# Second expert layer: norms taken tile by tile inside the attention steps, tokens routed in batches of 8 and 8 tiles, and the row tables built by VectorE and ScalarE

## The chip, the cores and the metric

The kernel runs on one core of a Trainium2 chip. The metric is the device time of one execution in microseconds (us). Three runs of the kernel before gave 407.81, 408.29 and 408.53 us; the median is 408.29 us.

## The reference, cut to what matters

Two layers follow one another, each an attention and an expert network, over 32 sequences of 64 tokens with 128 features. The change lies between the second attention and the second expert network:

```python
x = x + L1_attention(layernorm(x), ctx, ctx, mask, ...)   # 16 heads, softmax over 64 keys, output projection Wo
x = x + L1_experts(layernorm(x), router_w, w1, w2)        # 8 experts, each token takes its 2 best
...
# L1_experts: logits = x @ router_w.T; p = softmax(logits); the two largest p are normalised to sum to 1;
# y_e = gelu(x @ w1[e]) @ w2[e]; result = sum over the two chosen experts of share * y_e
```

So each token's layernorm must be there before its router logits, and every token's choice must be known before the rows of the tokens can be gathered by expert.

## The kernel before, in words

The 2048 tokens are 16 tiles of 128 (NT), and 4 tiles are a group (GT, NG). Every engine has its own program, written out by hand; semaphores order them. An engine works through its program in order, so a wait holds everything behind it on that engine.

**Attention (the loop over n).** The second attention runs in 32 units of half a tile of tokens (NS), all heads of a half at a time. In step n TensorE (PE) makes the scores of unit n + 2, transposes the probabilities of unit n (`turn_probs`), multiplies the values of unit n - 1 (`values`), transposes the heads of unit n - 2 (`turn_heads`, L1462), and on every second step transposes a finished tile (`turn_values`, L1468) or multiplies it by Wo (`outputs`). VectorE (DVE) follows in `attend(n)` (L1024 to L1057): the row maximum of the scores (L1030), the reciprocal of the denominators of unit n - 4 (L1035), the difference to the maximum (L1043), the division of the heads (L1049), and on odd n `add_heads` (L1018), which adds a finished tile to the residual X. ScalarE (ACT) takes the exponential and copies PSUM results. A tile is added to X some nine steps after its scores. PE runs to n = 37 and DVE to n = 39, since the last tiles come late.

**The norms of the second expert network.** Table `early_norms` (L1020) lets DVE do the statistics of whole groups at n = 32, 34, 38 and 39 (`norm_stats`, L788 and L791: four statistics and four aggregates) and the scaling of groups 0 and 1 at n = 36 and 37 (`norm_apply`, L805); groups 2 and 3 are scaled after the loop. Between the two GpSimd (POOL) computes 1/sqrt(variance + eps) of a group of four (L545, L547).

**Filler.** `keep_busy` is a matmul of 128x512 whose result nobody reads. `KEEP_AT` (L40) puts one ahead of steps 2, 3, 5, 6 and of steps 33 to 36.

**Routing.** After the loop PE transposes groups 0 and 1 (`turn_group`, L1296), makes their logits (16 small matmuls each with two parts), then does the same for group 2 and for group 3. DVE's `logit_differences` and `route` (L914 to L962) pick the two experts of each token, in two batches: tiles 0 to 11, then tiles 12 to 15.

**Row tables.** From the choices DVE computes, for each of the 2 x 2048 (token, expert) pairs, the place in a list sorted by expert. A one-hot product on PE turns this round into the row of each place: `one_lo` (32 tables of 128x128, which place within a tile), `one_hi` (which tile of the list) and `row_hi`, that is `one_hi` times the tile's number (part 0, done by POOL, L586) and `one_hi` times the offset of the partition (part 1, two DVE instructions, L1134 and L1135). PE starts when both are there, and takes `one_lo` in four batches of eight (L1137), 16 matmuls each. The sum becomes indices (L1142 to L1152), and POOL begins to gather rows (L582), 39 tiles of them, followed by the expert matmuls and a scatter. SP stores the normed rows for that gather, group by group, as they come.

Of the kernel before, what the change touches and what calls it, by code (L numbers as in the profile page):

```python
# [38 lines left out]
EW = ET + 1  # L39
KEEP_AT = {2: 1, 3: 1, 5: 1, 6: 1, 33: 1, 34: 1, 35: 1, 36: 1}  # L40
NW = 4
# [33 lines left out]
def build(nc, x_t, c_t, c_T, mask, w0, b0, dft, inv, ident, dcsel, gate0, up0, upb0, down0, downb0,  # L75
# [3 lines left out]
    with ctx:  # L79
# [3 lines left out]
        def sem(name):  # L83
            return ctx.enter_context(nc.semaphore(name))
# [111 lines left out]
        def normed_by(r, g):  # L196
            return NORMS.index((r, g)) + 1
# [71 lines left out]
        one_hi_ready = sem("one_hi_ready")  # L269
        row_hi_ready = sem("row_hi_ready")  # L270
        ones_ready = sem("ones_ready")
# [90 lines left out]
        spec_b, kv_b, q_b, att_b = bank[0:2], bank[2:4], bank[4], bank[5:7]  # L362
        turn_b = {(r, g): bank[g % 2] if r == 2 else bank[7] for r in range(PT) for g in range(NG)}
        turn_b[0, 1], turn_b[1, 3] = bank[6], bank[5]
# [3 lines left out]
        s_b, prbT_b, o_b, ot_b, y_b = [bank[4], bank[6]], bank[0:2], bank[2:4], bank[7], bank[5]  # L368
        NS = 2 * NT
        QUERY, KEY = 0, 1  # L370
        rank_b, rows_b = bank[6], bank[4]
# [112 lines left out]
        def _(pool):  # L484
# [94 lines left out]
            def fetch(i):  # L579
                if i >= NX:  # L580
# [3 lines left out]

            pool.wait_ge(one_hi_ready, 1)
            nc.gpsimd.tensor_tensor(row_hi[:, :, 0], one_hi, tile_s[:, :].unsqueeze(2).to_broadcast([P, NC, EW]),  # L586
                                    ALU.mult).then_inc(row_hi_ready, 1)
            pool.wait_ge(normed_stored, 16 * NG)
# [11 lines left out]
        def _(act):  # L600
# [16 lines left out]
            def exp_logits(k, lo, hi):  # L617
                act.wait_ge(ldif_ready, k + 1)
                nc.scalar.activation(lexp[:, lo:hi, :], ldif[:, lo:hi, :], ACT.Exp).then_inc(lexp_ready, 1)

            act.wait_ge(zeros_ready, 1)
# [97 lines left out]
            def copy_oT(t):  # L719
                act.wait_ge(oT_ready, t + 1)  # L720
                if t >= 2:
                    act.wait_ge(y_ready, t - 1)
                copy(oT[:, t % 2], y_b[:, 0:P]).then_inc(oT_copied, 1)

            for n in range(NS + 6):
# [12 lines left out]
                if n == 4:  # L738
                    copy_whole(NG + 3, y_b)
                if n >= 7 and n % 2 == 1:  # L740
                    copy_oT((n - 7) // 2)

            for g in range(NG):
                copy_turned(2, g)
            exp_logits(2, 0, NT - GT)
            exp_logits(3, NT - GT, NT)
            nc.scalar.activation(table_s[:, 1:2], table_s[:, 0:1], ACT.Gelu)

            def copy_exT(i):
# [21 lines left out]
        def _(dve):  # L771
# [242 lines left out]
            def add_heads(t):  # L1014
                dve.wait_ge(y_ready, t + 1)
                if t % GT == 0:
                    dve.wait_ge(crow_added, t // GT + 1)
                nc.vector.tensor_tensor(X[:, t, :], X[:, t, :], y_b[:, P:P + D], ALU.add).then_inc(y_added, 1)  # L1018

            early_norms = {  # L1020
                NS: (norm_stats, 0), NS + 2: (norm_stats, 1), NS + 4: (norm_apply, 0), NS + 5: (norm_apply, 1),
                NS + 6: (norm_stats, 2), NS + 7: (norm_stats, 3)}

            def attend(n):  # L1024
# [26 lines left out]
                if n >= 9 and n % 2 == 1:  # L1051
                    add_heads((n - 9) // 2)
                if n in early_norms:
                    work, g = early_norms[n]
                    if work is norm_stats:
                        dve.wait_ge(y_added, min(NT, (g + 1) * GT))
                    work(3, g)  # L1057

# [11 lines left out]
            norm_apply(2, NG - 1)  # L1070
            for n in range(3, NS + 8):
                attend(n)


            for g in range(2, NG):
                norm_apply(3, g)
            for k, lo, hi in ((2, 0, NT - GT), (3, NT - GT, NT)):
                logit_differences(k, 1, lo, hi)
                route(k, 0.0, lo, hi)

# [49 lines left out]
            step(ts(spot_hi[:, :], spot_hi[:, :], 1.0, None, ALU.add))  # L1130
            settle()
            tt(one_hi, row(ord_s[:, 0:EW], NC), col(spot_hi[:, :], EW), ALU.is_equal).then_inc(one_hi_ready, 1)
            dve.wait_ge(one_hi_ready, 1)
            ts(row_hi[:, 0:NT, 1], one_hi[:, 0:NT], nth_s[:, 0:1], None, ALU.mult)  # L1134
            ts(row_hi[:, NT:NC, 1], one_hi[:, NT:NC], nth_s[:, 1:2], None, ALU.mult).then_inc(row_hi_ready, 1)  # L1135
            for n in range(0, NC, 8):
                tt(one_lo[:, n:n + 8], row(ord_s[:, :], 8), col(spot_lo[:, n:n + 8], P), ALU.is_equal).then_inc(ones_ready, 1)  # L1137
# [47 lines left out]
        def _(pe):  # L1185
# [96 lines left out]
            def turn_group(r, g):  # L1282
# [8 lines left out]
                if (r, g) == (1, 3):  # L1291
                    pe.wait_ge(group_added, NG)
                if r == 2 and g >= 2:
                    pe.wait_ge(xT_ready, n - 1)
                for t in range(GT):
# [3 lines left out]
            def logits(f, r, g):  # L1299
                pe.wait_ge(ld[f"gate{f}"], 16)  # L1300
                pe.wait_ge(xT_ready, r * NG + g + 1 if f else (g // HG + 1) * HG)
                for j in range(g * GT, (g + 1) * GT):
                    last = mm((last_logit_b if (f, g) == (1, 3) else logit_b[f])[:, j * NE:(j + 1) * NE], xT[:, j * P:(j + 1) * P], gate_s[f][:, :])
                if g == NG - 1 or g == (NG - 2 if f else HG - 1):
                    last.then_inc(logits_ready[f], 1)
# [158 lines left out]
            def turn_values(t):  # L1464
                pe.wait_ge(o_ready, 2 * t + 2)
                if t >= 1:
                    pe.wait_ge(y_added, t)
                nc.tensor.transpose(y_b[:, 0:P], osb[:, t % 2].rearrange("p f j h d -> p (f j h d)"),  # L1468
                                    id_s[:, :]).then_inc(oT_ready, 1)

            def outputs(t):
                pe.wait_ge(oT_copied, t + 1)
                mm(y_b[:, P:P + D], oT[:, t % 2], wo_s[:, :]).then_inc(y_ready, 1)

            pe.wait_ge(hid_ready, UNITS)
            for n in range(NS + 6):
                if n in KEEP_AT:
# [24 lines left out]

            turn_group(2, 0)
            turn_group(2, 1)
            logits(1, 2, 0)
            logits(1, 2, 1)
            for g in range(2, NG):
                turn_group(2, g)
                logits(1, 2, g)

# [135 lines left out]
```

## Time and profile before

| | |
|---|---|
| median of the runs | 408.29 us (407.81 to 408.53) |
| the profiled execution, its own time | 407.57 us |
| its span, first to last instruction | 405.8 us |
| PE busy | 331.4 us (82%) |
| DVE busy | 232.1 us (57%) |
| ACT busy | 176.3 us (43%) |
| POOL busy | 137.6 us (34%) |

The span is what the trace covers; the time is some 1.8 us longer, for what lies around it. Times of single instructions below are from the start of the span. "L788" is line 788 of the kernel. A busy PE is not PE at its peak: matmuls overlap one another, and the profile models their ends. A releaser behind an arrow is the instruction whose end freed the one shown.

### The profile page before, as it was taken

The page shows a single profiled execution, that of the slowest core. Times are in us where ns is not written, and L with a number is a line of the kernel's source. Part 1 is how long each engine was busy: PE and PEld are TensorE (multiplying, and loading weights), DVE is VectorE, ACT ScalarE, POOL GpSimd, SP SyncE. Part 2 cuts the span into 40 slices and gives each one's busy share as a digit, 9 for nine tenths or more (in the row PEclk, how much of TensorE's full clock was granted, in tenths as well). Part 3 has the DMA queues.
Part 4 walks back from the last instruction along what each step waited for, and adds up shares of the span by engine and source line. Part 5 has one row for each costly group of instructions (what it writes and reads, how often), then busy time and mean ns, then how long its engine had stood idle before and what let it go on. Part 6 is the DMA issues. An engine that isn't in the chain of part 4 may idle for free.

```text
span 405.8 us, 8114 instructions
## 1 busy us (share of the span) xinstructions
PE 331.4 (82%) x2737; PEld 241.0 (59%) x2737; DVE 232.1 (57%) x704; ACT 176.3 (43%) x350; POOL 137.6 (34%) x170
## 2 busy tenths in 40 slices
PE   1998989889999999999999998711798887888710
PEld 1656557457666676664566665611498877777710
DVE  2737699497744624377677778589433333323206
ACT  8345423532484364445777773210044333333205
POOL 4111020120644521411200002202477777777730
PEclk9999999999999999999999999655699999999965
DMA  7910000000121332567333200200011111111236
GB/s 216 374 27 2 0 0 2 1 2 0 40 78 33 102 102 77 165 203 219 92 93 91 71 2 27 78 1 0 22 53 53 49 50 50 47 51 43 53 76 240
DMA packets 27177, 29.25 MB, mean 72 GB/s; under 512 B 4961, under 2 KB 21543, under 8 KB 26754
## 3 DMA queue, kind: packets, MB, share of 16 engines
q1 hardware_dynamic: 24642, 24.08, 19.3%
q0 software_dynamic: 2496, 4.66, 4.3%
q8 instruction: 23, 0.38, 0.4%
q14 instruction: 16, 0.13, 0.1%
HBM read 21.38 MB, written 7.80 MB: 72 GB/s over the span
## 4 chain that ended last, share of the span: by engine, by line
PE 26%; DVE 10%; issue 9%; POOL 8%; DMA 5%; ACT 1%; POOLq 0%; SPq 0%; DVEq 0%; ACTq 0%
PE bank L1187 18%; POOL arena L582 6%; PE bank L1444 5%; POOL expert_out L596 2%; DMA expert_out<-arena,to_i 2%; PE bank L1462 2%; DMA arena<-normed,from_i 2%; DVE shared L1137 1%; DMA shared<-expert_out 1%; PE bank L1296 1%; DVE X L1176 1%; DVE X L1181 1%; DVE shared L1134 1%; DVE stats L788 1%; DVE CT L805 0%
## 5 line engine op out<-in xcount | busy, mean ns | idle before, releaser
L602 ACT ACTIVATE arena<-bank 128x128 f32<-128x128 f32 (+1 forms) x71 | 23.1, 352 | 86.5 <-PE bank L1531 58.3
L545 POOL TENSOR_SCALAR veps<-mv 128x4 f32<-128x4 f32 x16 | 4.0, 252 | 151.2 <-DVE mv L791 151.0
L582 POOL DMA_INDIRECT arena<-normed,from_i x39 | 38.6, 989 | 19.6 <-issue 11.0
L596 POOL DMA_INDIRECT expert_out<-arena,to_i x39 | 39.3, 1008 | 11.9 <-issue 10.4
L1187 PE MATMUL bank<-arena 128*128 128x128 f32 x312 | 41.5, 276 | 0.0
L1187 PE MATMUL bank<-w_s,arena 128*128 x312 | 41.2, 275 | 0.0
L1187 PE MATMUL bank<-W,spec 128*128 128x128 f32 (+1 forms) x128 | 38.3, 443 | 1.8 <-ACT arena L602 1.8
L1171 DVE COPY arena<-bank 128x128 f32<-128x128 f32 x39 | 11.4, 291 | 48.4 <-DMA expert_out<-arena,to_i 35.3
L1187 PEld LDWEIGHTS bank<-w_s,arena 128*128 128x128 f32 x312 | 38.0, 192 | 0.1
L1187 PEld LDWEIGHTS bank<-arena 128*128 128x128 f32 x312 | 37.8, 191 | 0.0
L1187 PE MATMUL bank<-xT,up_s 128*128 128x512 f32 x72 | 37.7, 605 | 0.0
L762 ACT ACTIVATE arena<-bank 128x512 f32<-128x512 f32 x39 | 23.3, 597 | 24.7 <-PE bank L1187 24.7
L1158 DVE COPY arena<-w_s 128x512 f32 x39 | 21.0, 538 | 19.0 <-issue 12.1
L602 ACT ACTIVATE Ct<-bank 128x128 f32<-128x128 f32 (+1 forms) x80 | 28.2, 403 | 6.7 <-PE bank L1468 4.7
L1187 PEld LDWEIGHTS bank<-down_s,w_s 128*128 128x128 f32 x192 | 24.9, 192 | 7.6 <-issue 5.5
L730 ACT ACTIVATE qkv<-spec 128x512 f32<-128x512 f32 x32 | 20.2, 632 | 18.9 <-DVE spec L1043 18.9
L1187 PEld LDWEIGHTS bank<-W,spec 128*128 128x128 f32 x128 | 19.8, 198 | 11.6 <-issue 10.8
L1187 PE MATMUL bank<-down_s,w_s 128*128 128x128 f32 x192 | 25.8, 277 | 0.4 <-DVE w_s L969 0.4
L1531 PE MATMUL bank<-id_s,arena 128*128 128x128 f32 x39 | 12.1, 311 | 15.9 <-DMA arena<-normed,from_i 15.3
L1030 DVE TENSOR_REDUCE smax<-bank 128x8 f32<-128x512 f32 x32 | 21.8, 682 | 4.5 <-PE bank L1187 4.4
L688 ACT ACTIVATE w_s<-bank,upb_s 128x512 f32<-128x512 f32 x24 | 16.5, 687 | 17.3 <-PE bank L1187 17.2
L969 DVE TENSOR_TENSOR w_s<-w_s,bank 128x512 f32<-128x512 f32 x20 | 13.4, 678 | 16.4 <-ACT w_s L688 16.4
(204 smaller groups left out, 639.8 us busy)
## 6 DMA issues: line engine op xcount, KB each, us to landing
w_s<-in_w SPq DMA_DIRECT2D x2, 1024.0 KB, 5.4
shared<-expert_out SPq DMA_DIRECT2D x8, 256.0 KB, 5.1
stack<-w_s SPq DMA_DIRECT2D x8, 192.0 KB, 2.7
shared<-stack SPq DMA_DIRECT2D x16, 96.0 KB
stack<-arena SPq DMA_DIRECT2D x8, 192.0 KB, 4.6
arena<-stack SPq DMA_DIRECT2D x16, 96.0 KB
w_s<-in_w SPq DMA_DIRECT2D x2, 768.0 KB, 8.4
X<-in_x_t SPq DMA_DIRECT2D x4, 256.0 KB, 6.9
```

The lines of the kernel that those rows point to most:

```text
L582: nc.gpsimd.indirect_dma_start(ex[:, i % NX], None, normed[:, :], bass.IndirectOffsetOnAxis(ap=from_i[:, i:i + 1], axis=0)).then_inc(ex_lo ...
L596: nc.gpsimd.indirect_dma_start(expert_out[:, :], bass.IndirectOffsetOnAxis(ap=to_i[:, i:i + 1], axis=0), ey[:, i % 4], None, bounds_check= ...
L602: return nc.scalar.activation(dst, src, ACT.Copy)
L688: nc.scalar.activation(hid_at(i), up_b[i % 2][:, :], ACT.Silu, bias=upb0_s[:, e:e + 1]).then_inc(hid_ready, 1)
L730: nc.scalar.activation(prb[:, n % 2, :], sdif[:, n % 2].rearrange("p a k -> p (a k)"), ACT.Exp, scale=-SCALE).then_inc(prb_ready, 1)
L762: nc.scalar.activation(ehT[:, i % 2], eup_b[i % 2][:, :], ACT.Gelu).then_inc(eh_ready, 1)
L969: nc.vector.tensor_tensor(hid_at(i), hid_at(i), spread_b[k % 2][:, :], ALU.mult).then_inc(scaled_ready, 1)
L1030: step(nc.vector.tensor_reduce(smax[:, n % 2, :], sv, AX.X, ALU.max))
L1158: nc.vector.tensor_copy(w1_now[:, i % NW], w1_s[:, expert, :, :].rearrange("p k h -> p (k h)")).then_inc(w1_taken, 1)
L1187: return nc.tensor.matmul(dst, lhsT, rhs, start=start, stop=stop, **kw)
L1444: last = nc.tensor.transpose(prbT_b[n % 2][:, j * P:(j + 1) * P], prb[:, n % 2, j * P:(j + 1) * P], id_s[:, :])
L1531: nc.tensor.transpose(ext_b[i % 2][:, 0:P], ex[:, i % NX], id_s[:, :]).then_inc(exT_ready, 1)
```

## The change

- `early_norms` goes. Each tile has its statistics on DVE in the odd step after its `add_heads` (from n = 11), its aggregate in the next even step, and tiles 0 to 7 are scaled one at a time at n = 20, 22, 24, 26, 28, 29, 30 and 31. DVE's loop ends at n = 35, PE's at n = 33; what the steps after that held is written out behind the loop.
- `KEEP_AT` loses steps 33 to 36; four filler matmuls stand between the transposes and the logits of the tail.
- The last tile is transposed into another bank (`y_at`), so that it need not wait for the tile before it. The transposes of the last layer get banks of their own.
- The routing batches are tiles 0 to 7 and tiles 8 to 15. The scaling of group 3 stands between the first batch's differences and its `route`.
- Tables: part 0 of `row_hi` moves from POOL to DVE; part 1 moves from DVE to ACT; the last 8 of the 32 `one_lo` tables move from DVE to ACT, which makes them as relu(1 - |place - ordinal|) in eight instructions of 128x128 and one of 128x1024.

```diff
+LO_DVE = 24
-KEEP_AT = {2: 1, 3: 1, 5: 1, 6: 1, 33: 1, 34: 1, 35: 1, 36: 1}
+KEEP_AT = {2: 1, 3: 1, 5: 1, 6: 1}
...
-        turn_b = {(r, g): bank[g % 2] if r == 2 else bank[7] for r in range(PT) for g in range(NG)}
+        turn_b = {(r, g): bank[7] for r in range(2) for g in range(NG)}
+        turn_b[2, 0], turn_b[2, 1], turn_b[2, 2], turn_b[2, 3] = bank[4], bank[6], bank[0], bank[1]
...
+        y_at = [y_b[:, 0:2 * P]] * (NT - 1) + [ot_b[:, P:3 * P]]
...
-            pool.wait_ge(one_hi_ready, 1)
-            nc.gpsimd.tensor_tensor(row_hi[:, :, 0], one_hi, tile_s[:, :].unsqueeze(2).to_broadcast([P, NC, EW]),
-                                    ALU.mult).then_inc(row_hi_ready, 1)
             pool.wait_ge(normed_stored, 16 * NG)
...
+            def distance(n):
+                nc.scalar.activation(one_lo[:, n, :], ord_s[:, :], ACT.Abs, scale=-1.0, bias=spot_lo[:, n:n + 1]).then_inc(distances, 1)
...
+                if n == NS + 2:
+                    copy_turned(2, 0)
...
-            for g in range(NG):
-                copy_turned(2, g)
-            exp_logits(2, 0, NT - GT)
-            exp_logits(3, NT - GT, NT)
+            copy_turned(2, 1)
+            copy_turned(2, 2)
+            exp_logits(2, 0, NT // 2)
+            copy_turned(2, 3)
+            exp_logits(3, NT // 2, NT)
             nc.scalar.activation(table_s[:, 1:2], table_s[:, 0:1], ACT.Gelu)
+            act.wait_ge(ld["tables"], 16 * 5)
+            act.wait_ge(spot_lo_ready, 1)
+            for n in range(LO_DVE, LO_DVE + 4):
+                distance(n)
+            act.wait_ge(one_hi_ready, 1)
+            for c in range(TOP):
+                last = nc.scalar.activation(row_hi[:, c * NT:(c + 1) * NT, 1], one_hi[:, c * NT:(c + 1) * NT], ACT.Copy,
+                                            scale=nth_s[:, c:c + 1])
+            last.then_inc(nth_hi_ready, 1)
+            for n in range(LO_DVE + 4, NC):
+                distance(n)
+            act.wait_ge(distances, NC - LO_DVE)
+            nc.scalar.activation(one_lo[:, LO_DVE:NC], one_lo[:, LO_DVE:NC], ACT.Relu, scale=-1.0,
+                                 bias=all1[:, 0:1]).then_inc(last_ones_ready, 1)
...
+            apply_at = {20: 0, 22: 1, 24: 2, 26: 3, 28: 4, 29: 5, 30: 6, 31: 7}
...
+                if n in apply_at:
+                    tile_apply(apply_at[n])
+                if n >= 11 and n % 2 == 1:
+                    tile_stats((n - 11) // 2)
+                if n >= 12 and n % 2 == 0:
+                    tile_moments((n - 12) // 2)
...
-            for n in range(3, NS + 8):
+            for n in range(3, NS + 4):
                 attend(n)
-            for g in range(2, NG):
-                norm_apply(3, g)
-            for k, lo, hi in ((2, 0, NT - GT), (3, NT - GT, NT)):
-                logit_differences(k, 1, lo, hi)
-                route(k, 0.0, lo, hi)
+            norm_apply(3, 2)
+            add_heads(NT - 2)
+            tile_stats(NT - 3)
+            add_heads(NT - 1)
+            tile_stats(NT - 2)
+            tile_stats(NT - 1)
+            for t in range(NT - GT, NT):
+                tile_moments(t)
+            logit_differences(2, 1, 0, NT // 2)
+            norm_apply(3, 3)
+            route(2, 0.0, 0, NT // 2)
+            logit_differences(3, 1, NT // 2, NT)
+            route(3, 0.0, NT // 2, NT)
...
+            nc.vector.nop().then_inc(spot_lo_ready, 1)
             tt(one_hi, row(ord_s[:, 0:EW], NC), col(spot_hi[:, :], EW), ALU.is_equal).then_inc(one_hi_ready, 1)
+            tt(one_lo[:, 0:8], row(ord_s[:, :], 8), col(spot_lo[:, 0:8], P), ALU.is_equal).then_inc(ones_ready, 1)
             dve.wait_ge(one_hi_ready, 1)
-            ts(row_hi[:, 0:NT, 1], one_hi[:, 0:NT], nth_s[:, 0:1], None, ALU.mult)
-            ts(row_hi[:, NT:NC, 1], one_hi[:, NT:NC], nth_s[:, 1:2], None, ALU.mult).then_inc(row_hi_ready, 1)
-            for n in range(0, NC, 8):
+            tt(row_hi[:, :, 0], one_hi, col(tile_s[:, :], EW), ALU.mult).then_inc(tile_hi_ready, 1)
+            for n in range(8, LO_DVE, 8):
                 tt(one_lo[:, n:n + 8], row(ord_s[:, :], 8), col(spot_lo[:, n:n + 8], P), ALU.is_equal).then_inc(ones_ready, 1)
...
-            for n in range(NS + 6):
+            for n in range(NS + 2):
...
             turn_group(2, 0)
+            turn_values(NT - 2)
+            turn_values(NT - 1)
+            outputs(NT - 2)
             turn_group(2, 1)
+            outputs(NT - 1)
+            keep_busy(prbT_b[1][:, :], 1)
             logits(1, 2, 0)
             logits(1, 2, 1)
-            for g in range(2, NG):
-                turn_group(2, g)
-                logits(1, 2, g)
+            turn_group(2, 2)
+            keep_busy(prbT_b[1][:, :], 1)
+            logits(1, 2, 2)
+            keep_busy(prbT_b[1][:, :], 2)
+            turn_group(2, 3)
+            logits(1, 2, 3)
...
-            pe.wait_ge(row_hi_ready, 2)
+            pe.wait_ge(tile_hi_ready, 1)
+            pe.wait_ge(nth_hi_ready, 1)
             for n in range(NC):
-                if n % 8 == 0:
+                if n % 8 == 0 and n < LO_DVE:
                     pe.wait_ge(ones_ready, n // 8 + 1)
+                if n == LO_DVE:
+                    pe.wait_ge(last_ones_ready, 1)
```

`tile_stats`, `tile_moments` and `tile_apply` are the old `norm_stats` and `norm_apply` for one tile: one statistics instruction, one aggregate, one scaling, with the same waits; the semaphores towards POOL and PE still count whole groups.

## Rows read from the trace of the kernel before

**Rows 1.** Stretches (us): length, busy PE, PEld, DVE, ACT, POOL, PE clock, DMA share, GB/s
```profile
230.00:240.00 10.00, 10.00 (x160) 6.36 (x156) 7.83 (x23) 7.23 (x17) 0.00 (x0) 1.00 0.01 2
...
257.00:258.00 1.00, 0.88 (x4) 0.47 (x3) 0.81 (x4) 0.09 (x1) 0.09 (x1) 0.50 0.46 174
...
290.00:291.00 1.00, 1.00 (x2) 0.00 (x0) 0.44 (x2) 0.00 (x0) 0.95 (x1) 0.80 0.21 61
```

**Rows 2.** Groups, 200 to 243 us: busy us, mean ns | idle before, releaser
```profile
L1035 DVE RECIPROCAL orec<-bank 128x8 f32<-128x8 f32 x21 | 4.4, 207 | 8.9 <-PE bank L1462 8.9
```

**Rows 3.** Timeline, 247 to 252 us, the end of the attention steps: start, us
```profile
247.62 1.02 PE L1187 MATMUL bank<-up_s,id_s 128*128 128x512 f32 x2
...
248.08 0.86 DVE L788 BATCH_NORM_STATS2 stats<-X 128x6 f32<-128x128 f32 x4
...
248.97 0.38 DVE L791 BATCH_NORM_AGGREGATE mv<-stats 128x2 f32<-128x6 f32 x4
...
249.55 0.22 DVE L1049 TENSOR_TENSOR Ct<-bank,orec 128x64 f32<-128x64 f32 x1
...
249.75 1.04 POOL L547 TENSOR_TENSOR rstd<-veps,mhalf 128x4 f32<-128x4 f32 x1
...
249.89 1.11 DVE L805 TENSOR_SCALAR CT<-X,mv,rstd 128x128 f32<-128x128 f32 x4
...
251.74 1.11 DVE L805 TENSOR_SCALAR CT<-X,mv,rstd 128x128 f32<-128x128 f32 x4
```

**Rows 4.** Timeline, 254 to 262 us, transposes and logits
```profile
254.54 1.97 PE L1187 MATMUL bank<-gate_s,xT 128*128 128x8 f32 x16 [0.34 <-ACT xT L602]
...
258.65 1.85 PE L1187 MATMUL bank<-gate_s,xT 128*128 128x8 f32 x8 [0.78 <-ACT xT L602]
...
260.36 1.09 PE L1296 MATMUL bank<-id_s,CT 128*128 128x128 f32 x4
...
261.49 0.60 ACT L602 ACTIVATE xT<-bank 128x512 f32<-128x512 f32 x1 [2.98 <-PE bank L1296]
```

**Rows 5.** Timeline, 262 to 271 us, the two batches of routing
```profile
262.29 0.25 DVE L935 TENSOR_REDUCE lsum<-lexp 128x12 f32<-128x96 f32 x1 [1.20 <-ACT lexp L619]
...
266.53 0.19 DVE L917 TENSOR_REDUCE lmax<-bank 128x4 f32<-128x32 f32 x1
...
267.23 1.28 ACT L747 ACT_TABLE_LOAD   x1
267.24 0.19 DVE L935 TENSOR_REDUCE lsum<-lexp 128x4 f32<-128x32 f32 x1 [0.29 <-ACT lexp L619]
...
270.11 0.28 DVE L1090 COPY sel<-above 128x128 f32<-128x128 f32 x1
```

**Rows 6.** Timeline, 276 to 290 us, from the first table to the first gather
```profile
276.52 1.49 DVE L1132 TENSOR_TENSOR shared<-ord_s,spot_hi 128x1280 bf16<-128x1280 f32 x1
278.05 2.56 DVE L1134 TENSOR_SCALAR shared<-shared,nth_s 128x640 bf16<-128x640 bf16 x1
278.09 2.34 POOL L586 TENSOR_TENSOR shared<-shared,tile_s 128x1280 bf16<-128x1280 bf16 x1 [21.01 <-DVE shared L1132]
280.54 0.37 DVE L1135 TENSOR_SCALAR shared<-shared,nth_s 128x640 bf16<-128x640 bf16 x1
280.83 4.62 DVE L1137 TENSOR_TENSOR shared<-ord_s,spot_lo 128x1024 bf16<-128x1024 f32 x4
...
285.50 0.71 PE L1187 MATMUL bank<-shared 128*128 128x39 bf16 x16 [0.42 <-DVE shared L1137]
...
286.05 4.98 PE L1187 MATMUL bank<-up_s,id_s 128*128 128x512 f32 x6
...
288.45 1.24 POOL L582 DMA_INDIRECT arena<-normed,from_i  x1 [8.02 <-DVEq L1152]
```

**Rows 7.** Groups, whole span, ACT: busy us, mean ns | idle before, releaser
```profile
L766 ACT ACTIVATE shared<-shared,share 128x128 f32<-128x128 f32 x16 | 5.1, 389 | 10.5 <-DMA shared<-expert_out 10.4
...
L602 ACT ACTIVATE bres<-sel_s 96x1024 bf16<-96x1024 f32 x1 | 1.1, 1069 | 0.0
```

More of the change, by code:

```diff
@@ L269, in build @@
         one_hi_ready = sem("one_hi_ready")
-        row_hi_ready = sem("row_hi_ready")
+        tile_hi_ready = sem("tile_hi_ready")
+        nth_hi_ready = sem("nth_hi_ready")
+        spot_lo_ready = sem("spot_lo_ready")
+        distances = sem("distances")
+        last_ones_ready = sem("last_ones_ready")
         ones_ready = sem("ones_ready")
@@ L722, in copy_oT @@
                     act.wait_ge(y_ready, t - 1)
-                copy(oT[:, t % 2], y_b[:, 0:P]).then_inc(oT_copied, 1)
+                copy(oT[:, t % 2], y_at[t][:, 0:P]).then_inc(oT_copied, 1)
             for n in range(NS + 6):
@@ L1017, in add_heads, with tile_stats, tile_moments, tile_apply @@
                     dve.wait_ge(crow_added, t // GT + 1)
[L1018 to L1022, printed above, removed]
+                nc.vector.tensor_tensor(X[:, t, :], X[:, t, :], y_at[t][:, P:P + D], ALU.add).then_inc(y_added, 1)
+            def tile_stats(t):
+                n = normed_by(3, t // GT) - 1
+                dve.wait_ge(y_added, t + 1)
+                dve.wait_ge(xn_ready, n - 1)
+                step(nc.vector.bn_stats(stats[:, n % 2, t % GT, :], X[:, t, :]))
+            def tile_moments(t):
+                n = normed_by(3, t // GT) - 1
+                settle()
+                last = nc.vector.bn_aggr(mv[:, n % 2, t % GT, :], stats[:, n % 2, t % GT, :])
+                if t % GT == GT - 1:
+                    last.then_inc(stats_ready, 1)
+            def tile_apply(t):
+                n = normed_by(3, t // GT) - 1
+                dve.wait_ge(stats_ready, n + 1)
+                dve.wait_ge(rstd_ready, n + 1)
+                last = nc.vector.tensor_scalar(xn3[:, t // GT, t % GT, :], X[:, t, :], mv[:, n % 2, t % GT, 0:1],
+                                               rstd[:, n % 2, t % GT:t % GT + 1], ALU.subtract, ALU.mult)
+                if t % GT == GT - 1:
+                    last.then_inc(xn_ready, 1)
+            apply_at = {20: 0, 22: 1, 24: 2, 26: 3, 28: 4, 29: 5, 30: 6, 31: 7}
             def attend(n):
@@ L1052, in attend @@
                     add_heads((n - 9) // 2)
[L1053 to L1057, printed above, removed]
+                if n in apply_at:
[4 more added lines that the diff above has]
+                    tile_moments((n - 12) // 2)
             scale_hidden(UNITS - 2)
@@ L1292, in turn_group @@
                     pe.wait_ge(group_added, NG)
-                if r == 2 and g >= 2:
-                    pe.wait_ge(xT_ready, n - 1)
+                if (r, g) == (2, 0):
+                    pe.wait_ge(sdif_ready, NS)
                 for t in range(GT):
@@ L1302, in logits @@
                 for j in range(g * GT, (g + 1) * GT):
-                    last = mm((last_logit_b if (f, g) == (1, 3) else logit_b[f])[:, j * NE:(j + 1) * NE], xT[:, j * P:(j + 1) * P], gate_s[f][:, :])
-                if g == NG - 1 or g == (NG - 2 if f else HG - 1):
+                    last = mm((last_logit_b if f and g >= HG else logit_b[f])[:, j * NE:(j + 1) * NE], xT[:, j * P:(j + 1) * P], gate_s[f][:, :])
+                if g in (HG - 1, NG - 1):
                     last.then_inc(logits_ready[f], 1)
@@ L1465, in turn_values @@
                 pe.wait_ge(o_ready, 2 * t + 2)
-                if t >= 1:
+                if 1 <= t < NT - 1:
                     pe.wait_ge(y_added, t)
-                nc.tensor.transpose(y_b[:, 0:P], osb[:, t % 2].rearrange("p f j h d -> p (f j h d)"),
+                nc.tensor.transpose(y_at[t][:, 0:P], osb[:, t % 2].rearrange("p f j h d -> p (f j h d)"),
                                     id_s[:, :]).then_inc(oT_ready, 1)
@@ L1472, in outputs @@
                 pe.wait_ge(oT_copied, t + 1)
-                mm(y_b[:, P:P + D], oT[:, t % 2], wo_s[:, :]).then_inc(y_ready, 1)
+                mm(y_at[t][:, P:P + D], oT[:, t % 2], wo_s[:, :]).then_inc(y_ready, 1)
             pe.wait_ge(hid_ready, UNITS)
-            for n in range(NS + 6):
+            for n in range(NS + 2):
                 if n in KEEP_AT:
```

## The prediction, made blind

> **What bounds the kernel now.** I read the stretches first, then the groups of the attention steps, then the timeline from the last heads to the first gather. In the steady attention steps PE is busy 10.00 of 10 us at clock 1.00, DVE 7.83, ACT 7.23, POOL nothing [rows 1]: PE sets their pace, and DVE waits in each step for PE's transposed heads, 21 times for 8.9 us in all, 0.42 each [rows 2]. A tile's two steps leave DVE 0.85 us.
>
> Then PE stops being the bound. In the last steps a block of DVE statistics, 0.86 + 0.38, stands ahead of the last division of the heads at 249.55; scaling two groups takes 1.11 each behind it [rows 3]. The logits of the first two groups take 1.97 us for 16 instructions, those of the third 1.85 for 8: between them the clock fell [rows 4], to 0.50 by 257 to 258 [rows 1], after a stretch of short transposes and logits of 8 columns each. From 262.29 DVE routes alone, and a second batch of a third the tiles costs two thirds of the first [rows 5]. From 276.52 to 285.45 DVE makes tables; in the middle one instruction takes 2.56 us while POOL multiplies for 2.34, and its twin 0.37 as soon as POOL is done [rows 6]. The gather starts at 288.45 and POOL's gathers and scatters pace the rest, which the change does not touch. So what counts is how much earlier the sorted choices (270.11) and the last table product come.
>
> **Part 1, norms in the steps.** Per tile DVE gets one statistics instruction (0.86 / 4 = 0.22), one aggregate (0.38 / 4 = 0.10) and, for tiles 0 to 7, one scaling (1.11 / 4 = 0.28) [rows 3]: 0.60 per tile against 0.85 of waiting [rows 2]; only steps 28 to 31, with two scalings a pair, ask 0.88. Cost 0. The cover is the wait for heads; if hand-offs eat it, I bound the loss at 0.6 us (0.05 a step for twelve steps); no gain, since nothing leaves these steps. The waits added there (for POOL's rstd) are met two steps earlier. POOL's two small instructions for groups 0 and 1 and SP's stores of those groups move into the steps too: POOL is idle there, the DMA share is 0.01 [rows 1], and no load stands behind them in SP's queue.
>
> One rule speaks against this. POOL's power (1.04) beside four scalings left them at 1.11, as long as four scalings with POOL idle, 1.11 [rows 3]; so I charge nothing. The Trainium skill (GPSIMD Engine Reference, Key points) says that GpSimd shares its SBUF interfaces with VectorE and contends with two-port or two-input instructions; by it the two powers moved here would cost DVE up to 2.1 us more, and the trace agrees only in the table stage.
>
> **Part 2, the tail on PE.** The block of statistics ahead of the last division goes. Of its 1.24 I take 0.9, the rest being PE's and ACT's part of the steps (bounds 0 and 1.24): last division at 248.65. Behind it: two tile transposes 0.3, ACT's copy of group 0 ahead of its copies of the two tiles, 0.60 [rows 4] + 0.6, an output 0.2, four transposes 0.5, the last output 0.2: 2.4, to 251.05. Then, at full clock: filler 1.0 [rows 3]; logits of two groups 1.97; transposes 0.55 (half of 1.09); filler 1.0; logits 0.98; two fillers 2.0; transposes 0.55; copy 0.60 with hand-offs 0.2; logits 0.98 [rows 4]. Sum 9.85: logits done at 260.9. The last two fillers are pure delay for data that is there; they buy the clock.
>
> DVE meanwhile: last additions and statistics to 252.2, POOL's rstd to 253.7; the first batch's logits at 254.0, differences 0.45, scaling 1.11, then routing. From sum to next batch, 12 tiles took 266.53 - 262.29 = 4.24, 4 tiles 270.11 - 267.24 = 2.87 [rows 5], so 8 take about 3.55: to 259.15. That is ahead of 260.9, so PE sets the second batch: maximum to sum 0.8 (0.71 for 4 tiles), 3.55 to the choices: 265.25 for 270.11. **Gain 4.85.** If fillers overlap their neighbours it is 0.5 more; if DVE's chain lags a microsecond, it still fits in 1.75 us of DVE's wait.
>
> **Part 3, tables.** Before, DVE needed 1.53 + 2.78 (part 1 of the row table, beside POOL) + 4.62 = 8.93, then PE one batch of 0.71 [rows 6]. After, DVE does the first table 1.53, three batches at 4.62 / 4 = 1.16, and part 0: 6.5 with 1.49 for part 0. That price is not shown on DVE; L1132 has its shape and two inputs and took 1.49, which I take; bounds 0.74 (twice L1135) and 2.34 (POOL's). DVE ends 2.4 earlier, but PE has two batches left, not one, since the fourth waits behind the third: 2.4 - 0.7 = **gain 1.7**. ACT must have its tables by 283.8: from 276.55, eight distances at 0.39, two products of 640 elements at 0.8 (between 0.39 for 128 and 1.07 for 1024), one pass of 1.07 [rows 7], hand-offs 0.3, sum 6.1: 282.65, 1.15 to spare. Behind ACT's waits stands only the first copy of gathered rows, nine microseconds later. POOL's product leaves a queue that then waited 8.02 us for the indices [rows 6]: nothing gained there beyond the collision.
>
> For the same 640 elements DVE took 0.37 alone [rows 6], and ACT needs about twice that, so work is moved to the slower engine. With both on DVE, its 6.5 would be 6.5 + 0.74 + 1.16 = 8.4, and the gain 0.5. The Trainium skill (ScalarE: Activation LUTs, Rules for kernel authors) says to put relu, add and multiply on VectorE, not ScalarE; by it both would have stayed there, and the gain would be that 0.5. I keep 1.7: each ACT instruction is slower, as the rule has it, but ACT has nothing else to do there.
>
> **Sum.** 4.85 + 1.7 = 6.55. The profiled execution took 407.57 with a span of 405.8; that gives 401.0. The median of the runs stands 0.72 above the profiled one: **401.8**. A measurement can tell about 0.2% here, 0.8 us.
>
> **The rivals.**
> - *The clock falls in the new tail.* It fell before right after 16 logits matmuls of 8 columns [rows 1, 4], and the change keeps these in one stretch. Against: fillers stand on both sides. If it falls at 254, then transposes cost 2 x 0.55 more, three fillers 0.66 each (4.98 / 3 = 1.66 at half clock [rows 6]), logits 2 x 0.87: 4.8 lost. Part comes back, since filler from 286.05 had the clock rising by 290 to 291 [rows 1, 6]. Loss 2.5 to 4.8, result 404.3 to 406.6.
> - *Slower: the clock falls before 251, where the four fillers of steps 33 to 36 are gone.* Then PE's part of the 2.4 costs 1.0 more, the first filler 0.66, the first logits 1.75, and the 4.8 on top: 8.2 lost, 1.65 more than gained, 409.9. It decides only if the clock is down before the first new filler and stays down. Against: PE is busy at clock 1.00 until there, and the gaps left are below a microsecond each.
> - *DVE becomes the bound of the attention steps.* If each added instruction costs twice its time, 1.2 per tile against 0.85, eight tiles lose 2.8: 404.6. A collision of POOL's two powers with the scaling would add at most 2 x 1.04, less than that. It is what the Trainium skill's rule on the shared interfaces (GPSIMD Engine Reference, Key points) would do here. Against: DVE instructions of different tiles follow without a gap in the rows read.
> - *The tables do not get faster: ACT is late.* If the two functions new to it need another table, 1.28 [rows 5] makes 282.65 into 283.9, just at the limit; beyond that every microsecond is lost, up to the whole 1.7: 403.5.
>
> **How the numbers follow.** The forecast as summed has 0.57; its own range is 400.6 to 402.9 (part 0 and the 0.9 at their bounds, fillers overlapping). The clock falling late 0.24, DVE as the bound 0.07, ACT late 0.06, the slower case 0.06. The range 400.6 to 405.4 leaves out the slower case and the worse third of the late clock, and a tenth of the forecast's own spread. Faster by over 0.2% are all but the slower case and a little of the late clock: 0.91; within it 0.04; slower 0.05.
>
> **What would show it.** Right: clock 1.00 until PE's last logits near 261; sorted choices near 265; DVE's first idle step behind the first batch about 1.7 us long; part 0 on DVE near 1.5 with nothing beside it; ACT's pass done before PE's third batch. Wrong: logits of 8 instructions at 1.85; DVE without waits for heads in steps 20 to 31; PE waiting for ACT at the fourth batch; a first gather later than 283.

## The result, and the profile after

The changed kernel takes 401.13 us (median of 4 runs, 399.93 to 402.56) against 408.05 us: ratio 0.983, 95% interval 0.981 to 0.985. The forecast was 401.8. The profiled execution took 402.56 us with a span of 400.8 us; it is the slowest of the four, and its trace has a dip of TensorE's clock in the tail.

First the attention steps. The groups of the changed kernel from 200 to 243 us, as in [rows 2]:

```profile
L1079 DVE RECIPROCAL orec<-bank 128x8 f32<-128x8 f32 x21 | 4.3, 207 | 4.9 <-PE bank L1514 4.2
```

DVE still waits for PE's heads, 4.2 us instead of 8.9 [rows 2]. The timeline of one step on DVE shows where the rest went (start, us, what):

```profile
240.94 0.28 DVE L1042 TENSOR_TENSOR X<-X,bank 128x128 f32<-128x128 f32 x1
241.14 0.34 DVE L1061 TENSOR_SCALAR CT<-X,mv,rstd 128x128 f32<-128x128 f32 x1
241.40 0.29 DVE L1048 BATCH_NORM_STATS2 stats<-X 128x6 f32<-128x128 f32 x1
241.60 0.67 DVE L1074 TENSOR_REDUCE smax<-bank 128x8 f32<-128x512 f32 x1
...
242.21 0.21 DVE L1079 RECIPROCAL orec<-bank 128x8 f32<-128x8 f32 x1
```

Scaling and statistics stand between the addition and the next maximum, and the reciprocal comes at the end without a wait. PE's pace is untouched: from the first scores to the last it is 66.65 us, and 66.66 before.

The tail, same kernel, timeline, to be held against [rows 3 to 5]:

```profile
249.31 0.23 DVE L1093 TENSOR_TENSOR Ct<-bank,orec 128x64 f32<-128x64 f32 x1
...
252.21 1.92 PE L1239 MATMUL bank<-up_s,id_s 128*128 128x512 f32 x2
...
253.91 1.99 PE L1239 MATMUL bank<-gate_s,xT 128*128 128x8 f32 x16
...
255.95 0.23 DVE L941 TENSOR_REDUCE lmax<-bank 128x8 f32<-128x64 f32 x1 [2.40 <-PE bank L1239]
...
257.18 1.03 PE L1239 MATMUL bank<-gate_s,xT 128*128 128x8 f32 x8
...
258.06 1.96 PE L1239 MATMUL bank<-up_s,id_s 128*128 128x512 f32 x4
...
262.38 0.22 DVE L941 TENSOR_REDUCE lmax<-bank 128x8 f32<-128x64 f32 x1 [1.50 <-PE bank L1239]
...
266.73 0.28 DVE L1141 COPY sel<-above 128x128 f32<-128x128 f32 x1
```

The choices are sorted at 266.73, before 270.11 [rows 5]. The first filler takes 1.92 us, where one took 1.02 before [rows 3], and the two last take 1.96 together. The stretches of the same kernel (columns as in rows 1; the clock is the third number from the right; 1.00 is the upper of its two levels, 0.50 the lower) show the reason:

```profile
249.00:250.00 1.00, 0.74 (x7) 0.54 (x6) 0.83 (x4) 0.34 (x1) 1.00 (x1) 1.00 0.00 0
250.00:251.00 1.00, 0.74 (x5) 0.50 (x5) 0.86 (x4) 0.66 (x3) 0.04 (x1) 0.90 0.00 0
251.00:252.00 1.00, 1.00 (x7) 1.00 (x5) 0.66 (x4) 0.00 (x0) 0.00 (x0) 0.50 0.00 0
...
254.00:255.00 1.00, 1.00 (x11) 1.00 (x9) 0.00 (x0) 0.00 (x0) 0.98 (x1) 0.90 0.00 0
```

The tables, same kernel, against [rows 6]:

```profile
273.26 1.49 DVE L1184 TENSOR_TENSOR shared<-ord_s,spot_hi 128x1280 bf16<-128x1280 f32 x1
273.26 1.28 ACT L626 ACTIVATE shared<-ord_s,spot_lo 128x128 bf16<-128x128 f32 x4 [8.60 <-DVEq L1183]
...
274.79 1.55 ACT L764 ACTIVATE shared<-shared,nth_s 128x640 bf16<-128x640 bf16 x2 [0.24 <-DVE shared L1184]
275.80 1.48 DVE L1187 TENSOR_TENSOR shared<-shared,tile_s 128x1280 bf16<-128x1280 bf16 x1
...
277.21 2.35 DVE L1189 TENSOR_TENSOR shared<-ord_s,spot_lo 128x1024 bf16<-128x1024 f32 x2
...
277.53 1.15 ACT L770 ACTIVATE shared<-shared,all 128x1024 bf16<-128x1024 bf16 x1
...
279.61 1.25 PE L1239 MATMUL bank<-shared 128*128 128x39 bf16 x32 [0.42 <-DVE shared L1189]
...
283.09 1.24 POOL L589 DMA_INDIRECT arena<-normed,from_i  x1 [28.11 <-DVEq L1204]
```

From first table to first gather it is 9.83 us, before 11.93. ACT is done at 278.68, ahead of PE's last two batches, which run as one stretch of 1.25. No table load stands right before the functions new to ACT: its last one, for Gelu, lies at 263.17, and the first distance starts in the same hundredth as DVE's first table. The Trainium skill (ScalarE: Activation LUTs, Table sets: the hidden batching unit) says that cheap functions such as abs and relu are in every set; the trace agrees.

For the experiments I read the same marks in every trace. Here they are together (worked out from the timelines; us):

```
                      start   scores   division   choices   choices   tables    gather
                      to 1st  1st to   after      after     to first  to first  to end
                      scores  last     last       last      table     gather
before                174.99   66.66    7.90       28.46     6.41      11.93     117.35
changed               175.56   66.65    7.10       24.52     6.53       9.83     117.71
changed, again        175.53   66.66    7.10       22.85     6.52       9.84     118.00
tables only           174.56   66.66    7.90       27.71     6.52       9.84     118.11
norms only            174.95   66.66    7.10       22.85     6.42      11.93     117.99
no tail filler        175.02   66.65    7.10       22.71     6.52       9.84     117.46
without last two      174.74   66.67    7.10       21.60     6.52       9.84     118.03
second filler only    175.42   66.67    7.10       21.10     6.52       9.84     117.05
batches 12 and 4      175.23   66.66    7.10       25.25     6.53       9.83     118.10
12 and 4, exp first   174.98   66.66    7.11       23.09     6.52       9.84     117.71
tables all on DVE     175.54   66.66    7.10       22.85     6.42      11.03     117.20
group 1 late          176.67   66.66    7.61       23.36     6.53       9.83     117.55
more statistics       174.94   67.83    8.77       24.54     6.53       9.83     117.83
early filler          175.31   66.65    7.25       23.42     6.54       9.84     117.74
```

("scores" are the bias matmuls of the scores, "division" the last one of the heads, "choices" the copy of the sorted choices; "after last" counts from the last scores. Each row is one trace.) The first and the last column hold no line that the change edits, and they wander by a microsecond or more; the columns between repeat to hundredths. So an effect of a few tenths is read here in its column, not in the time of a run.

### The profile page after: what moved, and what is told of

Read it like the earlier page. It is cut to its first block, busy times and chain, and to the rows that moved or that the text cites. A ratio compares the mean times of both kernels' runs of the same rounds, so it can differ in the third digit from the quotient of the medians.

```text
span 400.8 us, 8140 instructions
## 1 busy us (share of the span) xinstructions
PE 329.7 (82%) x2737; PEld 239.1 (60%) x2737; DVE 229.1 (57%) x702; ACT 181.3 (45%) x361; POOL 135.0 (34%) x169
## 4 chain that ended last, share of the span: by engine, by line
PE 28%; issue 9%; POOL 8%; DVE 7%; DMA 5%; ACT 1%; POOLq 0%; SPq 0%; DVEq 0%; ACTq 0%
PE bank L1239 20%; POOL arena L589 5%; PE bank L1496 5%; POOL expert_out L600 3%; DMA expert_out<-arena,to_i 2%; PE bank L1514 2%; DMA arena<-normed,from_i 2%; DMA shared<-expert_out 1%; DVE X L1228 1%; PE bank L1348 1%; DVE X L1233 1%; DVE shared L1189 1%; PE bank L1520 0%; PE bank L1594 0%; DVE arena L1223 0%
## 5 line engine op out<-in xcount | busy, mean ns | idle before, releaser
L1239 PE MATMUL bank<-W,spec 128*128 128x128 f32 (+1 forms) x128 | 37.4, 435 | 1.8 <-ACT arena L606 1.8
```

The costliest lines, as they stand in the source:

```text
L1239: return nc.tensor.matmul(dst, lhsT, rhs, start=start, stop=stop, **kw)
```

## The experiments

**The changed kernel again.** No edit.

> The changed kernel, unaltered, a second time, since its four runs lay 2.6 us apart (399.93 to 402.56) and its only trace has the clock at 0.50 from about 251 to 254. Theory: that dip is what separates the slow runs from the quick ones. Then either the median is again near 401 and a new trace shows a dip of another length or none, with the first batch's logits read at about 1.4 us earlier where there is none. Rival: the dip is the same in every run and the spread has another source, such as the loads at the start; then the new trace has the dip again at the same place, and the runs differ before 175 us.

Median 400.98 (400.10 to 401.66), ratio 0.983 (0.981 to 0.985). Its trace has no dip (stretches):

```profile
250.00:251.00 1.00, 0.74 (x6) 0.51 (x6) 0.88 (x4) 0.64 (x3) 0.02 (x1) 1.00 0.00 0
251.00:252.00 1.00, 1.00 (x9) 0.76 (x7) 0.93 (x5) 0.52 (x1) 0.00 (x0) 1.00 0.00 0
```

and its timeline:

```profile
251.50 1.02 PE L1239 MATMUL bank<-up_s,id_s 128*128 128x512 f32 x2
252.37 1.85 PE L1239 MATMUL bank<-gate_s,xT 128*128 128x8 f32 x16
...
254.25 0.23 DVE L941 TENSOR_REDUCE lmax<-bank 128x8 f32<-128x64 f32 x1 [1.45 <-PE bank L1239]
...
260.68 0.22 DVE L941 TENSOR_REDUCE lmax<-bank 128x8 f32<-128x64 f32 x1 [1.49 <-PE bank L1239]
```

The first maximum comes 1.68 us earlier after the last scores than in the first trace, and the choices 1.67. So the dip costs 1.7 us where it happens. That it is what separates slow runs from quick ones is not shown: the five runs here still lie 1.6 apart, at mean granted clocks of 0.958 and 0.959, and the first four had 0.949, 0.955, 0.958 and 0.954 from the slowest to the quickest. The first and the last column suggest the start and the gathers as further sources; one trace per kernel does not settle it.

**The tables alone and the norms alone.** The first is the kernel before with the change's edits of the tables, the second the changed kernel without them. So "norms only" has the routing batches, the banks and the fillers of the tail as well. The core of the edit of the tables, as it goes into the first and is taken back in the second:

```diff
+LO_DVE = 24
...
-            nc.gpsimd.tensor_tensor(row_hi[:, :, 0], one_hi, tile_s[:, :].unsqueeze(2).to_broadcast([P, NC, EW]),
-                                    ALU.mult).then_inc(row_hi_ready, 1)
...
+            tt(row_hi[:, :, 0], one_hi, col(tile_s[:, :], EW), ALU.mult).then_inc(tile_hi_ready, 1)
```

> The kernel before with the change of the row tables alone. Theory: the parts add up, and the tables give what their stretch shows in the changed kernel: first table to first gather 11.93 us before, 9.83 after, so 2.1 us earlier: ratio 0.995. Rival: the gain shown there depends on the earlier routing, or the moved tables push something else back; then under 1 us, ratio over 0.9975.

> The changed kernel with the row tables made as before (part 0 on POOL, part 1 and all 32 tables on VectorE). Theory: what is left is the gain of the norms, the batches and the tail, 3.4 us where the clock dips and up to 5.4 where it holds: 403 to 405 us, ratio 0.987 to 0.992. The product on POOL beside VectorE's part 1 takes 2.5 us again. Rival: both gains overlap; then under 2.5 us.

Tables only: 406.12 us, ratio 0.996 (0.994 to 0.997). Norms only: 402.70, ratio 0.987 (0.985 to 0.990). With 408.02 before on that chip they gain 1.9 and 5.3, together 7.2; the whole change gained 7.0 there. The parts add up. In the columns: the tables give 11.93 - 9.84 = 2.09 and take back 0.11 ahead of them (the added instruction that signals ScalarE; without it, in norms only and in the next experiment, that column is 6.42); the norms with their tail give 28.46 - 22.85 = 5.61, or 4.86 against the 27.71 of tables only, where the clock fell later than in the trace of before.

**All tables on VectorE.** POOL and ScalarE make none:

```diff
-LO_DVE = 24
+LO_DVE = 32
...
-            for n in range(LO_DVE, LO_DVE + 4):
-                distance(n)
...
+            ts(row_hi[:, 0:NT, 1], one_hi[:, 0:NT], nth_s[:, 0:1], None, ALU.mult)
+            ts(row_hi[:, NT:NC, 1], one_hi[:, NT:NC], nth_s[:, 1:2], None, ALU.mult).then_inc(nth_hi_ready, 1)
...
```

> The changed kernel with all row tables on VectorE and nothing on POOL or ScalarE. Theory: most of the tables' gain comes from ScalarE's share; VectorE gets 2 x 0.37 and 1.2 us more, PE has one batch behind it instead of two (-0.5): first table to first gather 11.2 us instead of 9.8, so 1.4 us slower than the changed kernel: 402.4. Rival: the gain is mostly the collision with POOL that went; then 0.5 us slower at most.

401.68 us, ratio 0.986 (0.984 to 0.988), against 0.983 for the change: 1.3 us of 408 slower. Its timeline:

```profile
275.42 0.38 DVE L1167 TENSOR_SCALAR shared<-shared,nth_s 128x640 bf16<-128x640 bf16 x1
275.71 0.38 DVE L1168 TENSOR_SCALAR shared<-shared,nth_s 128x640 bf16<-128x640 bf16 x1
276.01 3.49 DVE L1170 TENSOR_TENSOR shared<-ord_s,spot_lo 128x1024 bf16<-128x1024 f32 x3
```

Without POOL beside them both parts take 0.38, where the first took 2.56 [rows 6]. The column shows the shares: 11.93 to 11.03, 0.90 us, for the collision with POOL that is gone (2.2 less on these two instructions, 1.4 more for part 0 on DVE, 0.1 less behind the first table); 11.03 to 9.84, 1.19 us, for ScalarE's share. Both theories held a part; ScalarE's is the larger.

**The fillers.** Three kernels: the first takes out all four fillers (the whole edit below), the second only the last two (its last line), the third the first and the last two (its first and last line), so that the second filler alone is left:

```diff
             outputs(NT - 1)
-            keep_busy(prbT_b[1][:, :], 1)
...
             turn_group(2, 2)
-            keep_busy(prbT_b[1][:, :], 1)
             logits(1, 2, 2)
-            keep_busy(prbT_b[1][:, :], 2)
```

> The changed kernel without the four filler matmuls of the tail. Theory: the fillers are worth their time only as the clock's keep. Without them the clock that falls near 251 does not come back at 254; logits then take 1.85 us for 8 instead of 1.0, transposes 1.1 instead of 0.6, but 4 us of filler go from PE's path, 2 of them for data that is there: within 1 us of the changed kernel either way. Rival A: the fillers are pure delay, 2 us faster. Rival B: the half clock costs more than they do, 2 us slower.

> The changed kernel without the last two fillers (those ahead of the transposes of group 3). Theory: they stand on PE's path for data that is there, and VectorE waits 1.5 us for the second batch's logits behind them. Without them, and with the clock held, that wait goes and VectorE's first batch sets the second: choices sorted 1.5 us earlier than in the changed kernel, near 399.5 us. Rival: the clock falls with them gone, the last eight logits take 1.85 us and the transposes 1.1, and 1.3 of the 1.5 goes again: no difference.

> The changed kernel with only the second filler (between transposes and logits of group 2, where PE waits for a copy by ScalarE anyway). Theory: besides the last two, the first filler is delay as well, since the first batch's logits were read 0.9 us earlier without it, at full clock: 2.0 to 2.4 us below the changed kernel if the clock lives to 257, near 399. Rival: the clock falls near 253 as it did without any filler, and the second batch's logits come no earlier than with all four: 399.5 to 401.

None: 399.43 us, ratio 0.980 (0.978 to 0.982). Without the last two: 399.23, 0.980 (0.978 to 0.982). Second only: 399.11, 0.979 (0.978 to 0.981). All three medians lie below the change's 400.98; their intervals just meet that of the change (0.981 to 0.985), so the columns and timelines decide. Without any, the clock fell at 253, and the timeline shows the price:

```profile
250.99 1.85 PE L1239 MATMUL bank<-gate_s,xT 128*128 128x8 f32 x16
...
252.88 0.23 DVE L941 TENSOR_REDUCE lmax<-bank 128x8 f32<-128x64 f32 x1 [0.59 <-PE bank L1239]
...
258.06 1.85 PE L1239 MATMUL bank<-gate_s,xT 128*128 128x8 f32 x8 [0.78 <-ACT xT L606]
260.01 0.23 DVE L941 TENSOR_REDUCE lmax<-bank 128x8 f32<-128x64 f32 x1 [1.65 <-PE bank L1239]
```

Eight logits take 1.85 as before the change [rows 4], and still the choices come 0.14 us earlier than with four fillers at full clock: the fillers cost what they save. And the gain of the tail does not hang on the clock: with it at 0.50 from 253 on, the choices still lie 28.46 - 22.71 = 5.75 ahead of before. (Its median is 1.5 us below that of the unaltered kernel, its traced run 0.6 above its own median; how much of the 1.5 is the tail, one trace does not say.) Without the last two, the clock falls inside the last eight logits, and DVE waits a little for them:

```profile
257.01 1.54 PE L1239 MATMUL bank<-gate_s,xT 128*128 128x8 f32 x8 [0.78 <-ACT xT L606]
...
258.66 0.22 DVE L941 TENSOR_REDUCE lmax<-bank 128x8 f32<-128x64 f32 x1 [0.25 <-PE bank L1239]
```

```profile
257.00:258.00 1.00, 0.99 (x7) 1.00 (x7) 0.90 (x6) 0.00 (x0) 0.00 (x0) 0.68 0.00 0
```

The expected gain was 1.5 with the clock held; the column gives 22.85 - 21.60 = 1.25. So the two fillers did hold the clock for the last logits (1.03 with them), at 1.80 us from their start to the next transposes. With the second only, the clock lives nearly as long as it is needed:

```profile
253.30 0.22 DVE L941 TENSOR_REDUCE lmax<-bank 128x8 f32<-128x64 f32 x1 [0.59 <-PE bank L1239]
...
256.87 1.08 PE L1239 MATMUL bank<-gate_s,xT 128*128 128x8 f32 x8 [0.78 <-ACT xT L606]
...
258.57 0.23 DVE L985 TENSOR_TENSOR comb<-prob,above 128x64 f32<-128x64 f32 x1
258.83 0.22 DVE L941 TENSOR_REDUCE lmax<-bank 128x8 f32<-128x64 f32 x1
```

```profile
257.00:258.00 1.00, 0.95 (x8) 0.85 (x8) 0.90 (x7) 0.00 (x0) 0.00 (x0) 0.85 0.05 8
258.00:259.00 1.00, 0.00 (x0) 0.00 (x0) 0.90 (x5) 0.00 (x0) 0.00 (x0) 0.50 0.00 0
```

The clock falls within the last logits, which take 1.08, 0.05 more than at full clock; DVE is not yet waiting for them. DVE's second batch follows its first without a wait: now DVE sets the end, 1.75 us earlier than with four fillers. The second filler alone is thus worth 22.71 - 21.10 = 1.61 against none: it runs while PE would wait for the copy of group 2. The first is paid nearly in full: without it the first maximum comes 11.21 after the last scores instead of 12.07. By the column this is the best of the versions run; in time it cannot be told from the one without the last two (0.980).

**The batches.** 12 and 4 tiles again, first with ScalarE's order of before, the edit below; then the same with the exponential of the first batch ahead of `copy_turned(2, 3)`, the copy of group 3:

```diff
-            exp_logits(2, 0, NT // 2)
             copy_turned(2, 3)
-            exp_logits(3, NT // 2, NT)
+            exp_logits(2, 0, NT - GT)
+            exp_logits(3, NT - GT, NT)
...
-            logit_differences(2, 1, 0, NT // 2)
             norm_apply(3, 3)
-            route(2, 0.0, 0, NT // 2)
-            logit_differences(3, 1, NT // 2, NT)
-            route(3, 0.0, NT // 2, NT)
+            for k, lo, hi in ((2, 0, NT - GT), (3, NT - GT, NT)):
+                logit_differences(k, 1, lo, hi)
+                route(k, 0.0, lo, hi)
...
```

> The changed kernel with the batches of before, 12 and 4 tiles, and the scaling of group 3 ahead of the first batch. Theory: the split is worth little, as what counts is the norms in the steps and the clock. The third group's logits end about 2.3 us after the second's; then 1.75 to the sum, 4.24 and 0.71 + 2.87: choices sorted about 0.7 us later than in the changed kernel at full clock: 401.5 to 402. Rival: the split is most of the gain of the norms, and it is 2 us or more slower.

> The changed kernel with batches of 12 and 4 tiles, but the exponential of the first batch ahead of ScalarE's copy of group 3. Batches of 12 and 4 alone cost 2.4 us to the sorted choices (91.91 us after the first scores, 89.51 in the changed kernel), with VectorE waiting 2.5 us for the exponential. Theory: that wait, not the split, was the cost: the exponential stood behind the copy of the last group and two fillers. Without it the sum starts 2 us earlier and the choices are sorted 89.5 to 90 us after the first scores: within 0.5 us of the changed kernel. Rival: the split itself is worth it; then still over 1.5 us slower.

The first: 402.70 us, ratio 0.988 (0.986 to 0.990), 2.40 us in the column, where I had expected 0.7; the rival fitted better. Its timeline has the wait:

```profile
259.31 0.25 DVE L959 TENSOR_REDUCE lsum<-lexp 128x12 f32<-128x96 f32 x1 [2.51 <-ACT lexp L623]
```

The second: 400.83 us, ratio 0.983 (0.981 to 0.986), 0.24 in the column, and the wait is gone:

```profile
256.90 0.25 DVE L959 TENSOR_REDUCE lsum<-lexp 128x12 f32<-128x96 f32 x1 [0.35 <-ACT lexp L623]
```

So the split itself is worth a quarter of a microsecond. What counts is that no copy which waits for a later group stands ahead of an exponential on ScalarE. The kernel before had that order too, and its wait was 1.20 [rows 5]; it had no fillers ahead of that group, but that they are what makes it 2.51 here was not run. Of the 5.61 us of the tail, 2.40 thus hang on the batches and ScalarE's order together, and 28.46 - 25.25 = 3.21 are left for the norms, the banks and the fillers.

**How far the steps cover.** Two kernels: one with three more statistics per tile (first hunk; results unused), one with a group's scaling moved behind the steps (second hunk):

```diff
...
+                if t < NT - GT:
+                    for k in range(3):
+                        step(nc.vector.bn_stats(spare[:, 3 * (t % 4) + k, :], X[:, t, :]))
...
-            apply_at = {20: 0, 22: 1, 24: 2, 26: 3, 28: 4, 29: 5, 30: 6, 31: 7}
+            apply_at = {20: (0,), 22: (1,), 24: (2,), 26: (3,), 34: (4, 5, 6, 7)}
```

> The changed kernel with three more statistics instructions for each of tiles 0 to 11 in the attention steps (0.65 us per tile on VectorE, results unused). Theory: the waits for PE's heads that are left (4.2 us in 21 steps, 0.4 per tile) are the whole cover, and the tiles with scaling have less: 0.1 to 0.2 us lost per tile in the first four, 0.4 or more in the eight others, 2.5 to 3.5 us in all. Rival: the queue of finished scores ahead of PE gives more cover than the waits show; then under 1 us.

> The changed kernel with the scaling of tiles 4 to 7 moved out of the steps 28 to 31 to step 34, where the last heads are divided. Theory: what lies in the steps before 32 costs nothing, what lies behind them costs its time: 4 x 0.28 = 1.1 us on VectorE, less the 0.4 that it waits there for the last heads: 0.7 to 1.1 us slower. Rival: PE's tail has room for it (fillers, waits for copies); then no difference.

More statistics: 403.31 us, ratio 0.988 (0.986 to 0.991), 2.3 above the change's 400.98. Only 1.17 of it is seen by the last scores; at the last division it is 2.84, at the choices 2.86. DVE's wait for heads falls to 0.9 (groups from 200 to 243 us) and DVE is busy 42.15 of 43 us:

```profile
L1083 DVE RECIPROCAL orec<-bank 128x8 f32<-128x8 f32 x20 | 4.0, 201 | 0.9 <-PE bank L1518 0.9
```

```profile
200.00:243.00 43.00, 42.01 (x653) 26.61 (x652) 42.15 (x145) 29.11 (x73) 2.53 (x4) 1.00 0.24 72
```

36 statistics of 0.86 / 4 [rows 3] are 7.7 us; 2.9 came through. The 4.8 that did not are near the 4.0 by which DVE's idle time ahead of that reciprocal fell (4.9 to 0.9), so the waits are most of the cover. Why more than half of the loss shows only between scores and division was not taken apart.

Group 1 late: 402.48 us, ratio 0.987 (0.984 to 0.989). In the columns the last division and the choices are 0.51 later than in the change, less than the 0.7 to 1.1 expected. The rest of the difference in time does not lie there: this trace reaches the first scores 1.1 us later than the latest of the others, in a part with the same work; why was not settled.

**Filler earlier.**

```diff
-KEEP_AT = {2: 1, 3: 1, 5: 1, 6: 1}
+KEEP_AT = {2: 1, 3: 1, 5: 1, 6: 1, 33: 1}
...
             turn_group(2, 0)
+            keep_busy(prbT_b[0][:, :], 1)
             turn_values(NT - 2)
```

> The changed kernel with one filler more ahead of step 33 and one behind the transposes of group 0, where PE waits for VectorE and ScalarE. Theory: the dip of the clock at 251 in one trace comes of PE's light work from 247 to 251; with it filled the clock is 1.00 from 245 to 261 and no run is above 401.7, while the fillers cost up to 0.5 us, as part of their time was a wait: median 400.5 to 401.5. Rival: the fillers stand on the path of the last heads and cost their 1.0 each: 402.5 or more.

401.49 us (401.10 to 401.62), ratio 0.983 (0.981 to 0.986); the clock is 1.00 to 262, no run is above 401.7, and the choices are 0.57 later. But the unaltered kernel had no run above 401.7 on its second chip either. So the cost is shown, the cause of the dip is not.

## Why the prediction was right or wrong, point by point

- **Steps cost nothing:** shown. 66.66 before and 66.65 after; DVE's waits paid. The rival of DVE as the bound did not come, and it begins about where the waits end (more statistics). POOL's powers beside the steps cost nothing either.
- **Last division 0.9 earlier:** 0.80. From there to the last output 2.4 was forecast; at full clock it is 251.67 - 249.29 = 2.4.
- **Chain on PE 9.85** (its terms add up to 9.83): at full clock 8.9 (251.67 to the end of the last logits, 260.57). The terms that were too large: four fillers at 1.0 each, while from their starts to the next matmul it is 0.87, 0.94 and, for the last two, 1.80, 0.4 less in all; and the first logits, 1.97, with the next matmul 1.70 behind their start. The rest are matmuls that overlap their neighbours.
- **Choices 4.85 earlier:** 5.61 at full clock, 3.94 with the dip. DVE's wait behind the first batch, forecast 1.75, was 1.5.
- **"They buy the clock":** this step failed. I let the last two fillers stand as the price of the clock. They did hold it, but only for the last logits, 1.03 instead of 1.54, and cost 1.80: without them the choices come 1.25 earlier. Nor did I see that PE's wait for a copy hides the second filler and not the first.
- **The clock falls late (0.24):** it did in the only trace of the first four runs, but just before 251, not at 254, and it came back at 254 under the first filler and the logits. Cost 1.7, not 2.5 to 4.8. It lay between this rival and the slower one: of that one's condition the first half was met (down before the first filler, which starts at 252.21), the second (staying down) was not. Of the four traces with this tail unaltered (the change, again, norms only, tables all on DVE), one has it.
- **Tables 1.7 earlier:** 2.1, less 0.11 for the signal that I had not counted. Part 0 took 1.48 for 1.49. Two terms were mis-sized by about 0.2 each: DVE took 6.30 for 6.5, and PE's last two batches, as one stretch of 1.25, 0.54 more than before where I took 0.7.
- **Work to the slower engine:** a product of 640 elements took 0.78 on ACT (two in 1.55) and 0.38 on DVE. With everything on DVE the gain is 0.90, forecast 0.5, and 1.2 us are lost. The Trainium skill (ScalarE: Activation LUTs, Rules for kernel authors) puts such work on VectorE; per instruction the trace agrees, and for this stretch it does not: ACT had stood idle for 8.60 us there, and its share is worth the 1.19.
- **ACT late:** no; it had about 1.5 us to spare, forecast 1.15.
- The sum 6.55 (408.29 - 6.55 is 401.74) against about 7 is near in part by luck: tail and tables were taken too small (7.6 in the columns at full clock, 5.9 with the dip), the dip was left out of the sum, and start and gathers differ by a microsecond between traces.

## What to carry to other kernels

Work moved under another engine's bound is free as long as the wait it fills is there; count that wait per step first, and find the place where it ends. A filler for the clock was paid nearly in full here where PE bounds the path: keep the one that stands where PE waits anyway, and try taking out the others one at a time. On an engine that works in order, look for a copy of a later batch ahead of a small step that an earlier batch is waiting for.

## What the runs showed of the hardware

The same program on the same inputs had the clock at 1.00 through 245 to 261 in one trace and at 0.50 from 251 to 254 in another, after the same PE work, busy 0.74 of the microsecond ahead of it in both. Of the nine traces whose code is the same up to there, one has the fall. In the kernel before it fell at 256 to 257 (0.64 in that stretch, 0.50 in the next [rows 1]), and with the same code up to there it fell at 258 to 259 when only the tables were changed, which alone makes the choices 0.75 us earlier (27.71 for 28.46). So the clock of this tail, with its gaps on PE, was not the same in every run, and the difference was worth 1.7 us.
